# Four attention blocks on one core: each engine leaves out waits on semaphore values that it has already waited for

## The diff under test

Each of TensorE, ScalarE and VectorE keeps, while the program is built, the highest value of each semaphore that it has already waited for. A wait for a value no higher than that is left out: the engine works through its stream in order, so what it has waited for once holds for all that follows. The first wait for each new value stays. Order, banks and operations are the same. All waits of the three engines are treated alike, some 70 places; the core of the diff is this:

```diff
         @block.tensor
         def _(pe):
+            reached = {}
+
+            def unmet(done, value):
+
+                met = reached.get(id(done), 0) >= value
+                reached[id(done)] = max(reached.get(id(done), 0), value)
+                return not met
+
...
                 if "row_max" in last:
-                    pe.wait_ge(max_done, last["row_max"])
+                    if unmet(max_done, last["row_max"]):
+                        pe.wait_ge(max_done, last["row_max"])
                 if "exps" in last:
-                    pe.wait_ge(exps_done, last["exps"])
+                    if unmet(exps_done, last["exps"]):
+                        pe.wait_ge(exps_done, last["exps"])
...
                 elif kind == "scores":
                     bank_free(step)
-                    pe.wait_ge(q_stored, nth("store_q", l, b))
+                    if unmet(q_stored, nth("store_q", l, b)):
+                        pe.wait_ge(q_stored, nth("store_q", l, b))
                     if i < PER:
-                        pe.wait_ge(k_even_stored, nth("store_k_even", l, b))
-                    else:
-                        pe.wait_ge(k_odd_stored, nth("store_k_odd", l, b))
+                        if unmet(k_even_stored, nth("store_k_even", l, b)):
+                            pe.wait_ge(k_even_stored, nth("store_k_even", l, b))
+                    else:
+                        if unmet(k_odd_stored, nth("store_k_odd", l, b)):
+                            pe.wait_ge(k_odd_stored, nth("store_k_odd", l, b))
                     score(step, 0)
...
                 elif kind == "row_max":
                     if l == 0:
-                        dve.wait_ge(max_zeros_ready, b + 1)
-                    dve.wait_ge(scores_done, nth("scores_end", l, b, i))
+                        if unmet(max_zeros_ready, b + 1):
+                            dve.wait_ge(max_zeros_ready, b + 1)
+                    if unmet(scores_done, nth("scores_end", l, b, i)):
+                        dve.wait_ge(scores_done, nth("scores_end", l, b, i))
```

More of the change, by code:

```diff
@@ L374, in _ @@
                 elif kind == "fold_wv":
[L375 removed]
+                    if unmet(wv_in, 16):
+                        pe.wait_ge(wv_in, 16)
                     bank_free(step)
@@ L425, in _ @@
                     if l == 0:
-                        pe.wait_ge(ident_in, 16)
-                    pe.wait_ge(max_done, max(nth("row_max", l, b, PER * i + g) for g in range(PER)))
+                        if unmet(ident_in, 16):
+                            pe.wait_ge(ident_in, 16)
+                    if unmet(max_done, max(nth("row_max", l, b, PER * i + g) for g in range(PER))):
+                        pe.wait_ge(max_done, max(nth("row_max", l, b, PER * i + g) for g in range(PER)))
                     for qc in range(NCH):
@@ L453, in _ @@
                     if l == 0:
-                        pe.wait_ge(v_ones_ready, b + 1)
-                    pe.wait_ge(v_stored, nth("store_v", l, b))
-                    pe.wait_ge(exps_done, max(nth("exps", l, b, PER * i + g) for g in range(PER)))
+                        if unmet(v_ones_ready, b + 1):
+                            pe.wait_ge(v_ones_ready, b + 1)
+                    if unmet(v_stored, nth("store_v", l, b)):
+                        pe.wait_ge(v_stored, nth("store_v", l, b))
+                    if unmet(exps_done, max(nth("exps", l, b, PER * i + g) for g in range(PER))):
+                        pe.wait_ge(exps_done, max(nth("exps", l, b, PER * i + g) for g in range(PER)))
                     for kc in range(NCH):
@@ L489, in _, with unmet @@
         def _(act):
+            reached = {}
+            def unmet(done, value):
+                met = reached.get(id(done), 0) >= value
+                reached[id(done)] = max(reached.get(id(done), 0), value)
+                return not met
             act.dma_start(const[:, :], constants).then_inc(const_in, 16)
             act.dma_start(vec[:, :, :], vectors).then_inc(vec_in, 16)
-            act.wait_ge(warm_ready, 1)
+            if unmet(warm_ready, 1):
+                act.wait_ge(warm_ready, 1)
             nc.scalar.activation(blank_exp[:, :], blank[:, 0:1], ACT.Exp)
@@ L647, in _ @@
                 elif kind == "turn_back":
-                    dve.wait_ge(divided, max(nth("divide", l, b, p) for p in range(2)))
+                    if unmet(divided, max(nth("divide", l, b, p) for p in range(2))):
+                        dve.wait_ge(divided, max(nth("divide", l, b, p) for p in range(2)))
                     nc.vector.transpose(att[b][:, :], o_tok[b][:, :, :, :].rearrange("p n i d -> p (n i d)")
```

264 lines of the change are left out of this document (176 added, 88 removed).

## The program it belongs to

```python
h = group_norm(x) * gn_w + gn_b
q, k, v = (t @ w.T + b for w, b in ...)        # t is h as (batch, tokens, channels)
attn = softmax(einsum('bhqd,bhkd->bhqk', q, k) * scale)
o = einsum('bhqk,bhkd->bhqd', attn, v)
x = (o @ wp.T + bp).reshape(x.shape) + x       # for each of the four blocks
```

## Where the time went without the edit

| what | value |
|---|---|
| median of 3 runs | 91.32 us (91.22 to 91.32) |
| the profiled execution, its own time | 91.06 us |
| its span in the profile | 89.3 us |
| TensorE busy | 82.3 us, 92% |
| VectorE busy | 66.2 us, 74% |
| ScalarE busy | 46.4 us, 52% |
| GpSimd busy | 7.5 us, 8% |
| granted TensorE clock, by stage | 1.00 in all |
| instructions recorded | 2244 |

### Profiler output for the unedited kernel

The page is one execution under the profiler, slowest core; times in us unless marked ns, Lnnn a source line. Parts: engine busy times, 40 slices in busy tenths (PEclk is TensorE's granted clock), DMA queues, the critical chain, the costliest instruction groups (busy, mean ns, idle before and its releaser), DMA issues.

```text
span 89.3 us, 2244 instructions
## 1 busy us (share of the span) xinstructions
PE 82.3 (92%) x820; PEld 60.5 (68%) x820; DVE 66.2 (74%) x173; ACT 46.4 (52%) x110; POOL 7.5 (8%) x21
## 2 busy tenths in 40 slices
PE   5959979999999999999999999999999998988890
PEld 5947858975675787895577456779957456477770
DVE  1467799899527999969993689995996179676841
ACT  2804046882399013669357731348765972446730
POOL 7640000000020001100000200020000000120000
PEclk9999999999999999999999999999999999999999
DMA  1992000000000000000000000000000000000013
GB/s 25 234 341 84 0 0 7 0 0 4 7 0 0 0 0 0 7 4 0 0 7 0 0 0 7 0 0 0 0 7 0 0 0 0 4 7 0 0 29 88
DMA packets 2026, 1.93 MB, mean 22 GB/s; under 512 B 352, under 2 KB 1504, under 8 KB 2016
## 3 DMA queue, kind: packets, MB, share of 16 engines
q1 hardware_dynamic: 1728, 1.71, 6.3%
q10 hardware_dynamic: 288, 0.08, 0.4%
HBM read 1.53 MB, written 0.26 MB: 20 GB/s over the span
## 4 chain that ended last, share of the span: by engine, by line
PE 82%; DVE 7%; issue 3%; ACT 3%; POOL 1%; DVEq 0%; ACTq 0%; POOLq 0%
PE ps L340 17%; PE ps L347 14%; PE ps L459 12%; PE ps L396 8%; PE ps L449 6%; PE ps L429 4%; PE ps L465 4%; PE ps L357 4%; PE ps L410 3%; PE ps L470 2%; PE ps L386 2%; DVE xs L654 2%; ACT probs L545 2%; PE ps L363 2%; PE ps L484 2%
## 5 line engine op out<-in xcount | busy, mean ns | idle before, releaser
L636 DVE TENSOR_REDUCE neg_max<-ps 128x2 f32<-128x512 f32 x48 | 30.4, 682 | 2.9 <-PE ps L340 2.6
L545 ACT ACTIVATE probs<-ps 128x512 f32<-128x512 f32 x48 | 26.1, 600 | 8.9 <-PE ps L449 8.6
L347 PE MATMUL ps<-q,k_even 32*128 32x256 f32 x96 | 16.5, 392 | 0.0
L340 PE MATMUL ps<-k_odd,q 32*128 32x256 f32 x96 | 16.3, 389 | 0.0
L340 PE MATMUL ps<-k_even,q 32*128 32x256 f32 x96 | 16.3, 394 | 0.0
L347 PE MATMUL ps<-q,k_odd 32*128 32x256 f32 x96 | 14.9, 396 | 0.0
L449 PE MATMUL ps<-max_rows,first_rows 32*128 32x512 f32 x48 | 14.8, 521 | 0.0
L459 PE MATMUL ps<-probs,v_heads 128*32 128x256 f32 x192 | 12.7, 385 | 0.2 <-ACT probs L545 0.2
L340 PEld LDWEIGHTS ps<-k_odd,q 32*128 32x128 f32 x96 | 11.4, 184 | 0.7 <-issue 0.5
L347 PEld LDWEIGHTS ps<-q,k_even 32*128 32x128 f32 x96 | 10.8, 184 | 1.1 <-issue 0.7
L340 PEld LDWEIGHTS ps<-k_even,q 32*128 32x128 f32 x96 | 10.5, 184 | 1.4 <-DVE q L616 1.2
(11 more groups left out here) (73 smaller groups left out, 105.3 us busy)
## 6 DMA issues: line engine op xcount, KB each, us to landing
w<-in_w SPq DMA_DIRECT2D x4, 256.0 KB, 4.9
xs<-in_x SPq DMA_DIRECT2D x2, 129.0 KB, 2.5
out<-xs SPq DMA_DIRECT2D x4, 64.0 KB, 1.5
const<-in_constants ACTq DMA_DIRECT2D x1, 65.5 KB, 2.7
ident<-in_identity SPq DMA_DIRECT2D x1, 64.0 KB, 3.4
wv<-in_wv_last SPq DMA_DIRECT2D x1, 64.0 KB, 4.9
vec<-in_vectors ACTq DMA_DIRECT2D x1, 14.0 KB, 2.7
```

What stands on the lines that cost most here:

```text
L340: return mm(ps(*step)[:, qc * T:(qc + 1) * T], q[b][of, qc * CHUNK:(qc + 1) * CHUNK], (k_odd if i >= PER else k_even)[b][of, :], start=Tru ...
L347: return mm(ps(*step)[:, kc * T:(kc + 1) * T], (k_odd if i >= PER else k_even)[b][of, kc * CHUNK:(kc + 1) * CHUNK], q[b][of, :], start=kc ...
L545: nc.scalar.activation(probs[b][:, i, :, :].rearrange("p c t -> p (c t)"), ps("scores_t", l, b, i)[:, :], ACT.Exp, scale=SCALE).then_inc(e ...
L636: nc.vector.tensor_reduce(neg_max[b][:, i // PER, :, ROWS * (i % PER)], src, AX_X, ALU.max, negate=True).then_inc(max_done, 1)
```

## Expected

TensorE, busy for 92% of the span, was taken to bound the kernel, a separate wait costing its sequencer about 0.11 us. Terms of 0.2 + 0.35 + 0.7 + 0.2 = 1.45 us off 91.32 gave 89.9 us, range 88.3 to 90.9.

## Timing with the edit

The edit saved 1.4% of the run time.

The changed kernel takes 90.11 us (median of 5 runs, 89.80 to 90.25) against 91.32 for the kernel before; the ratio is 0.986, with a 95% interval from 0.983 to 0.988. The forecast was 89.9 us. The page of the change, whose execution took 90.11 us, answers to the earlier trace rows: busy time in us, share of the span, instructions.

What follows compares the result with a forecast made beforehand.

Steps and rivals of the forecast that it cites:

- (a): Block 0, start of VectorE's maxima: head 7's first load loses its separate wait; 0.2 us gained, between 0 and 0.49.
- most of the 0.11 us: Block 0: head 7's first load, waiting for k_odd itself, saves most of a separate wait's 0.11 us.
- (b): Block 0: VectorE's other idle time, 0.15 + 0.37 us, shrinks by 0.35 of 0.52 us.
- VectorE's own part: Block 0, maximum at 16.98: a VectorE instruction really waited for gains about 0.07 us without its separate wait.
- two to three such bursts lie ahead of these two gaps: Block 0: two to three bursts with separate waits precede VectorE's gaps of 0.15 and 0.37 us, each losing 0.14 us.
- (c): Blocks 1 and 2: 16 bursts of scores and scores_t; 5 x 0.14 = 0.7 us gained, between 0 and 2.2.
- About one in three: Blocks 1 and 2: share of the compared stretches that showed the 0.14 us loss, taken as 5 of 16 bursts.
- (d): Blocks 1 to 3, single instructions starting just when their separate wait lets them: five times some 0.05, 0.2 us gained.
- most stay: Of the chain's eight "issue" pieces of 0.12 to 0.14 us after 12 us, most remain in the change.
- Hidden: Rival: TensorE's sequencer is far enough ahead everywhere; 91.1 to 91.4 us, chance 0.10.
- Full gain: Rival: the stagger of 0.375 us comes off nearly every burst; about 87.7 us, chance 0.09.
- Slower: Rival: denser matmuls write PSUM more often, lengthening VectorE's and ScalarE's reads; 91.7 us at 60 ns each, chance 0.03.

Runs made afterwards that it cites:

- the kernel with the scores alone: Kernel before, with waits for old values left out on TensorE in the steps of scores and transposed scores only; 1.004 of before.
- all but the scores: Kernel before, with waits for old values left out on TensorE everywhere but in the steps of scores and transposed scores; 0.993 of before.
- the best order: The change, with the wait whose value comes latest asked first, so that it rides on the instruction; 89.75 us, 0.982 of before.
- Latest first with nothing left out: Kernel before with all waits kept, the wait whose producer comes latest asked first on TensorE, VectorE and ScalarE; 90.28 us, 0.987 of before.
- the kernel with the load moved: Waits for old values left out on TensorE's scores and transposed scores only, plus 30 separate waits in the ten warm-up matmuls; 91.14 us, 0.998 of before.
- VectorE and ScalarE alone: Kernel before, with waits for old values left out on VectorE and ScalarE only, TensorE keeping its 207 separate waits; 0.999 of before.
- latest last and left out: The change, with the latest wait asked last, so that where two waits remain the late one sits in the separate wait; 90.20 us, 0.986 of before.

## Review

### Why the prediction was right, and where not

**Direction and size.** Right. Separate waits do delay TensorE, leaving them out brings 1.2 us, and TensorE holds nearly all of it. **Mechanism.** Right in kind, wrong in weight: I gave bursts 1.18 us and single handovers 0.2, and they brought about 0.55 and 0.73. The sum of 1.45 us even meets the working stretch, 1.44. That is luck, since too much for bursts and too little for handovers cancelled.

**(a) Start of the maxima, 0.2.** Over-sized: 0.49 to 0.43 us, so 0.06. Two steps failed. The wait itself saves less than "most of the 0.11 us". VectorE's store of k_odd, before and in the change:

```profile
8.36 0.54 DVE L629 TENSOR_SCALAR k_odd<-ps,vec,const 128x256 f32<-128x256 f32 x1
...
8.54 0.54 DVE L745 TENSOR_SCALAR k_odd<-ps,vec,const 128x256 f32<-128x256 f32 x1
```

The load came 9.02 - 8.90 = 0.12 us behind it, and comes 9.13 - 9.08 = 0.05 us behind it now. And "closer issue of the heads between saves a little more" did not come: the loads did start together (within 0.01 us), but the burst's end didn't follow. TensorE in order of time in the change, the passes of one head:

```profile
9.46 0.37 PE L372 MATMUL ps<-q,k_odd 32*128 32x256 f32 x1
...
9.67 0.37 PE L372 MATMUL ps<-q,k_odd 32*128 32x256 f32 x1
...
9.89 0.37 PE L372 MATMUL ps<-q,k_odd 32*128 32x256 f32 x1
```

The passes start 0.21 to 0.22 us apart, as they did before (9.34, 9.55 and 9.77 for the head that ended at 10.14), so the earlier issue did not shorten them. The matmuls that start at 9.88 to 9.89 end at 10.26, and the first maximum, which keeps two waits, starts 0.11 us later, at 10.37. I had forecast 10.05; 0.18 us of the difference is that q was stored later here than in the execution of before, and the other 0.14 us is what these two steps had too much.

**(b) Gaps of VectorE in block 0, 0.35.** Over-sized: 6.73 to 6.60 us, so 0.13. VectorE's own part came as it was set, 0.07. These matmuls, before and in the change, release the maxima at 16.98 and 16.97:

```profile
16.50 0.37 PE L340 MATMUL ps<-k_even,q 32*128 32x256 f32 x1
...
16.55 0.37 PE L365 MATMUL ps<-k_even,q 32*128 32x256 f32 x1
```

The maximum came 0.11 us behind the end of its matmul, and comes 0.05 us behind it now. TensorE's part was set at 0.28 and is 0.06 to 0.07 us. The step that failed is "two to three such bursts lie ahead of these two gaps", each at 0.14 us.

**(c) Bursts of blocks 1 and 2, 0.7.** Together (a), TensorE's part of (b) and (c) made 1.18 us of the forecast; the kernel with the scores alone brought 0.55 in its working stretch. The single price was near: the burst of 1.24 us fell by 0.17 in the change, that of 1.11 by 0.03. What was too high was how many bursts pay it. The residual additions that end block 0 and block 2 for image 1, in order of time, in before and then with the scores alone:

```profile
32.74 0.48 DVE L654 SCALAR_TENSOR_TENSOR xs<-ps,bias,xs 128x256 f32<-128x256 f32 x1
...
76.87 0.48 DVE L654 SCALAR_TENSOR_TENSOR xs<-ps,bias,xs 128x256 f32<-128x256 f32 x1 [0.19 <-PE ps L465]
```

```profile
32.70 0.48 DVE L746 SCALAR_TENSOR_TENSOR xs<-ps,bias,xs 128x256 f32<-128x256 f32 x1
...
76.56 0.48 DVE L746 SCALAR_TENSOR_TENSOR xs<-ps,bias,xs 128x256 f32<-128x256 f32 x1 [0.19 <-PE ps L521]
```

Between them lie 44.13 us in before and 43.86 with the scores alone, so blocks 1 and 2 gained 0.27 us, where 0.7 was set: two bursts' worth at 0.14 instead of five. "About one in three" was drawn from two pairs of stretches. The other 0.28 us fell in block 0: 0.06 up to the eleventh maximum, and 0.22 behind it, where the prediction had no term.

**(d) Single handovers, 0.2.** Under-sized: all but the scores brought 0.73 us. The step that failed is "most stay", said of the eight "issue" pieces because the transposition at 12.89 and the projection at 50.62 keep a separate wait. They do, and the pieces shrank all the same, from 0.14 to 0.04 and from 0.12 to 0.03. I had counted which steps keep a separate wait, and not what it waits for. Before, the normalised input was asked twice and sat in both. After, the separate wait holds only the scaled weights, which were scaled by 42.3 us, and the late value rides on the matmul. By the count, 42 steps lose their late value from the separate wait, where I had five places.

**VectorE and ScalarE.** 0.07 us was set for one maximum, and nothing for ScalarE; the working stretch gives both together 0.37 us. Their shares were not run apart. The rule of the Trainium skill that I weighed ("VectorE: DVE Perf Modes", section "The DRAIN you can't avoid": a semaphore costs nothing extra) was measured on copies back to back. For maxima back to back the trace agrees: they start 0.60 us apart before and 0.60 in the change, which has no separate wait between them. At a handover, which the section did not measure, a separate wait costs, as the 0.11 against 0.05 us at the maximum of (b) shows.

**The rivals.** Hidden is out by the interval. Full gain is out too: a full stagger per burst wasn't there to be had, since one wait a head lay mostly beside the array's work. Yet the best order reached 1.66 us. Slower is out: the maxima take 683 ns against 682, the exponentials 600 in both.

**What stays open.** How the 1.44 us split between fewer instructions and freed late values. Latest first with nothing left out brought 1.13 us (0.87 in the working stretch). What leaving out brings hangs on the order: 0.53 us where the latest was first in both kernels (0.79 in the working stretch), 2.31 where it was last in both, each against its own runs of before (2.39). Both edits together brought 1.66, less than the 1.21 plus 1.13 that the single ones would add up to, so the two overlap. And why 18 more late values in separate waits cost only 0.09 us in one kernel is not settled: those steps may lie off the path, but I haven't shown it.

### What to carry to other kernels

Before costing a wait, read two things: whether the issuing engine is behind (a second separate wait a head cost 0.12 us, the first 0.01 to 0.04), and which value sits on the instruction and which in the separate wait ahead. Ask for the value that comes last first, never ask for one twice, and leave out old ones: the first of these alone brought 1.13 us, and all of them 1.66 of 91.4. A count of the instructions removed says little: 93 of them brought 0.55 us, 71 others 0.73.

### What the runs showed of the hardware

A code load can hold up output writes. While 16 KB of code were loaded for 1.13 us, nine of 144 packets of one write stayed back until the load was done, and the next write's issue grew from 0.37 to 1.63 us. Leaving waits out had put that load there. A kernel that ends with a write can so become slower by an edit on another engine. Its 12 runs spread from 90.99 to 92.34 us, those of the kernel with the load moved, but for one, from 90.80 to 91.17.

The time outside of the span isn't constant. It is 90.11 - 88.08 = 2.03 us in the profiled execution of the change, and 2.01 to 2.07 in the kernels with VectorE and ScalarE alone, latest first and left out, and latest last and left out. In the ten others it is 1.78 to 1.87 (1.78 in before; the 1.76 given there is from the rounded span). The page tells the four apart: they show two code loads on queue 14 in the span, the ten three or four; in the four the trace has the last load only after the span. That the late load is the cause is not shown.

With that the books of the two profiled executions close. They took 91.06 and 90.11 us, 0.95 apart. The working stretch gives 1.44 us; against it stand 0.18 for the later first store of q, 0.06 between the last residual and the end of the span, and 0.25 outside of it. The median of before lies another 0.26 us above its profiled execution, which makes the 1.21.
